# Moving the stores' issue to SyncE, and other work to ScalarE, in a chain of five gather-and-sum passes

## Chip, core and metric

The kernel runs on one core of one Trainium2 chip. The metric is the time of one execution on the device in microseconds (us). The engines are TensorE (PE in the rows; PEld is its weight load), VectorE (DVE), ScalarE (ACT), GpSimd (POOL) and SyncE (SP). Each has its own in-order queue of instructions; a row with a q after the engine's name (SPq, ACTq) is an instruction of that queue which does no arithmetic, such as the issue of a DMA.

## The reference

`x` is 100000 x 64, with 50000 edges `src -> dst` (`dst` sorted), a type of 0 to 7 and a weight for each edge. Four residual layers follow each other, each on `h = max(layernorm(x), 0)`:

```
x = x + sage(sage(h))            # two layers: relu(h W_self + mean over edges of h[src] W_neigh + b)
x = x + segment_sum(h[edge_index[1]], edge_index[0])       # as gathered the other way round
x = x + relu(sum over r of segment_sum((h[src] W_r) where type == r) + h W_loop^T)
x = x + segment_sum(h[src] * weight, dst)
return x
```

The layernorm has no scale or shift: it subtracts the row's mean and divides by sqrt(variance + 1e-5).

## The kernel before

A first part, `place_edges`, sorts and tabulates the edges and, beside that, makes the first norm and product. Then `phase` is called five times, as A and B (the two sage layers), C (second layer, with norms), D (the relational layer) and E (the last). Each handles some 208 slots. A slot is 128 x 4 nodes (a tile of 128 partitions x 256 numbers, 128 KB) and at most two chunks of 128 edges.

In each phase GpSimd gathers the 392 chunks by indirect DMAs (L672), eight to a group, into `far`. Per slot, VectorE multiplies the gathered rows by one-hots of the node's column, `hot`, into `spread` (L870). A second one-hot, `place`, says which partition an edge goes to: in A, B and D VectorE makes it by one compare (L861); in C and E (`BY_ACT`) ScalarE makes it by three `Abs` (L758) and one `Relu` (L763). TensorE multiplies `place` by `spread` into `ps_sum` (L699, in C and E after the residual tile at L696), and VectorE adds the result into `agg` (L934). Further steps by phase:

- A: mean and own term (L951, L959), transposes (L712), product with both weights (L719 for the bias, L721), copied out by ScalarE (L810). Two tiles are stored per slot, `Y` and `S`.
- B: mean, own term, and residual (L970). SP fetches two tiles per slot, `hb` and `xb`; one is stored.
- C: the norm of the gathered rows, a group at a time (L880 to L901), and the norm of the new block, two slots at a time: `total`, `centre`, `squares`, `variance`, `root`, `reciprocal`, and `last` (L1011, one VectorE instruction over 128 x 512). The new block is stored as `X` and its norm as `H`, the latter by `store_normed`.
- D: gathered rows by type, transposed (L732) and multiplied (L741); `h W_loop` from a transposed tile (L712, L804, L692). SP fetches two tiles and stores one.
- E: as C without the block norm; the edge's weight is folded into `hot`.

The order of work on each engine is a list of (function, slots ahead), handed to `steps`. One pass of an engine's loop (`Fori`) holds four slots, and a slot's buffers come back every four. Who waits for whom is written by hand with `until`. The stores are in ScalarE's list in A, B, C and E, and in SP's in D. A store or fetch is a load of the block's number from a table in SBUF into a register (`value_load`), its range check, a wait, and the DMA.

Of the kernel before, what the change touches and what calls it, by code (L numbers as in the profile page):

```python
# [5 lines left out]
N, D, E, REL = 100000, 64, 50000, 8  # L6
C, K, U = 4, 3, 4
# [4 lines left out]
G = 8  # L12
# [11 lines left out]
PC = 16  # L24
NP = NB * BLK // (128 * PC)
FREED = 1024
BY_ACT = ("C", "E",)
FAR = 1.0e6
EPS = 1e-5
ROUND = float(3 << 22)  # L30
# [454 lines left out]
def phase(nc, io, keepers, tag, a, rows_of, h_of, x_of, weights, bias, x_to, h_to,  # L485
          degrees=False, weighted=False, relational=False, sage=False, norm=True, edge_norm=False, chained=False):

    with ExitStack() as ctx:
# [10 lines left out]
        by_act = tag in BY_ACT  # L499
# [54 lines left out]
        taken, primed = sem(q("slot_taken")), sem(q("primed"))  # L554
        gathered, landed = S("gathered"), sem(q("landed"))
        if edge_norm:
            edge_total, edge_centred, edge_squared, edge_varied, edge_rooted, edge_inverse, edge_scaled = (
                sem(q(n)) for n in ("edge_total", "edge_centred", "edge_squared", "edge_varied", "edge_rooted", "edge_inverse", "edge_scaled"))
        if degrees:
            clamped, inverse = S("clamped"), S("inverse")  # L560
        if relational:
# [63 lines left out]
        def store(eng):  # L625

            def stage(n, u, r):
                b = eng.value_load(ids[0:1, 1, bass.ds(n, 1)], min_val=0, max_val=NB + U - 1)  # L628
                until(eng, added[u] if chained else mixed[u], r + 1)
                if bias:  # L630
                    for k in range(2):
                        eng.dma_start(view(io[h_to[k]])[bass.ds(b, 1), :, :].rearrange("b p w -> (b p) w"), made[:, u, k, :]).then_inc(stored[u], 16)
                for t, src in () if bias else ((x_to, xn), (None if norm else h_to, hn)):
                    if t is not None:
                        eng.dma_start(view(io[t])[bass.ds(b, 1), :, :].rearrange("b p w -> (b p) w"), src[:, u, :]).then_inc(stored[u], 16)  # L635
            return stage
# [11 lines left out]
        @block.sync  # L648
        def _(sp):
            def fetch_block(t, dst, arrived, used, first_only=False):  # L650
                def stage(n, u, r):
                    b = sp.value_load(ids[0:1, 3 if first_only else 0, bass.ds(n, 1)], min_val=0, max_val=NB + U)
                    until(sp, used[u], r)
                    sp.dma_start(dst[:, u, :], view(io[t])[bass.ds(b, 1), :, :].rearrange("b p w -> (b p) w")).then_inc(arrived[u], 16)
                return stage

            own_ahead, x_ahead = lead if relational else 5, 8 if chained else norm_lead + 3
            steps(sp, [*([(fetch_block(h_of, hb, own_in, turn_out if relational else whole, relational), own_ahead)] if own else []),
                       *([(fetch_block(x_of, xb, x_in, summed if chained else mixed, chained), x_ahead)] if x_of else []),
                       *([(store(sp), 0)] if relational else [])])  # L660
            if relational:
                land(sp, stored, n_out, 0)
            if own:
                land(sp, own_in, 1, own_ahead)
            if x_of:
                land(sp, x_in, 1, x_ahead)
# [15 lines left out]
        def _(pe):  # L682
# [32 lines left out]
            def product(n, u, r):  # L715
                until(pe, turn_out[u], r + 1)
                v, c = before(u, r, 2)
                until(pe, mixed[v], c)
                nc.tensor.matmul(ps_mix[u % 2][:, :], keepers["ones3"][:, :], keepers[bias][:, :], start=True, stop=False, skip_group_check=True)  # L719
                for j in range(2):  # L720
                    mm = nc.tensor.matmul(ps_mix[u % 2][:, j * 256:(j + 1) * 256], turned[:, u % 2, j, :],  # L721
                                          keepers[weights][:, :, :, :].rearrange("p c s d -> p (c s d)"), start=False, stop=(j == 1), skip_group_check=True)
                mm.then_inc(product_made[u], 1)


# [17 lines left out]
                mm.then_inc(messages, 1)  # L743

            if relational:
                steps(pe, [(transpose, 13, "pair"), (front, 5), (multiply, 12, "pair"), (turn, 6)])
            elif bias:
                steps(pe, [(product, 1), (turn, 2), (front, 5)])
            else:
                steps(pe, [(front, 5)])  # L750

        @block.scalar
        def _(act):
# [17 lines left out]
            def root(n, u, r):  # L771
                if u % 2 == 1:
                    until(act, varied[u // 2], r + 1)
                    nc.scalar.activation(st[:, 2, u - 1:u + 1, :], st[:, 1, u - 1:u + 1, :], ACT.Sqrt, bias=eps[:, :], scale=1.0 / D).then_inc(rooted[u // 2], 1)

            def kinds_evacuate(m, u, r):
                until(act, kinds_turned, m + 1)
                act.sem_inc(taken, 1)
                until(act, messages, m - 1)
                nc.scalar.activation(kind_turned[:, u % 2, :, :], ps_kind[u % 2][:, :, :], ACT.Copy).then_inc(kinds_out, 1)  # L780
# [8 lines left out]
            def edge_squares(g):  # L789
                until(act, edge_centred, g + 1)  # L790
                act.sem_inc(taken, 1)
                until(act, edge_varied, g)
                nc.scalar.activation(edge_sq[:, :, :], far[:, bass.ds(g * G + 1, G), 0:D], ACT.Square).then_inc(edge_squared, 1)  # L793

            def edge_root(g):
                until(act, edge_varied, g + 1)
# [15 lines left out]

            of_edges = [(edge_squares, 14, "group"), (edge_root, 11, "group")] if edge_norm else []
            if relational:
                steps(act, [(kinds_evacuate, 13, "pair"), (evacuate, 6), (receive, 12, "pair"), *([(placing, 7)] if by_act else [])])
            elif norm:
                steps(act, [(root, 1), (squares, 2), (placing, 7), *of_edges, (store(act), 2), (store_normed(act), 0)])
            elif bias:
                steps(act, [(activate, 1), (evacuate, 2), *([(placing, 7)] if by_act else []), (store(act), 0)])
            elif sage:  # L820
                steps(act, [*([(placing, 7)] if by_act else []), (store(act), 0)])
            else:
                steps(act, [(placing, 7), *of_edges, (store(act), 2)])
            if chained:
                land(act, stored, 1, 2)
                if norm:
                    land(act, h_stored, 1, 0)
            elif not relational:
                land(act, stored, n_out, 0)

        @block.vector
        def _(dve):
# [64 lines left out]

            def edge_scale(g):
                until(dve, edge_inverse, g + 1)
                rows = far[:, bass.ds(g * G + 1, G), 0:D]  # L900
                v.scalar_tensor_tensor(out=rows, in0=rows, scalar=0.0, in1=edge_st[:, 0, 3, :].unsqueeze(2).to_broadcast([128, G, D]),  # L901
                                       op0=ALU.max, op1=ALU.mult).then_inc(edge_scaled, 1)
                if isinstance(g, int) and g == NG - 1:
                    dve.wait_ge(edge_scaled, NG)
                    dve.sem_inc(edge_scaled, FREED)
# [82 lines left out]
            def centre(n, u, r):  # L988
                if u % 2 == 1:
                    until(dve, totalled[u // 2], r + 1)  # L990
                    v.scalar_tensor_tensor(out=cd2(xc, u), in0=wide2(0, u), scalar=1.0 / D, in1=cd2(xn, u),
                                           op0=ALU.mult, op1=ALU.add).then_inc(centred[u // 2], 1)

# [5 lines left out]
            def reciprocal(n, u, r):  # L999
                if u % 2 == 1:  # L1000
                    until(dve, rooted[u // 2], r + 1)
                    v.reciprocal(st[:, 3, u - 1:u + 1, :], st[:, 2, u - 1:u + 1, :]).then_inc(inverted[u // 2], 1)

            def last(n, u, r):
                if u % 2 == 1:
                    until(dve, inverted[u // 2], r + 1)
                    dve.sem_inc(taken, 1)
                    until(dve, h_stored[u - 1], r * 16)
                    dve.sem_inc(taken, 1)
                    until(dve, h_stored[u], r * 16)  # L1010
                    v.scalar_tensor_tensor(out=cd2(hn, u), in0=cd2(xc, u), scalar=0.0, in1=wide2(3, u),  # L1011
                                           op0=ALU.max, op1=ALU.mult).then_inc(normed[u // 2], 1)

            if degrees:
                v.memset(far[:, 0:1, :], 0.0).then_inc(primed, 1)
# [32 lines left out]
            if degrees:  # L1048
                steps(dve, [*([(relate, 8)] if relates else []), (add_up, 3), (clamp, 3), (add_own, 2), (invert, 3), (average, 3), (spreading, 5)])
            elif relational:  # L1050
                steps(dve, [(kinds, 14, "pair"), (add_up, 3), (choose, 10, "pair"), (mix, 1), (spreading, 5)])
            elif norm:
                steps(dve, [*([(relate, 8)] if relates else []), *early, (centre, 2), (variance, 1), (add_up, 3), *late, (total, 3), (reciprocal, 0), (last, 0), (spreading, 5)])
            elif sage:
                steps(dve, [(add_up, 3), (mix, 1), (average, 3), (add_own, 2), (spreading, 5)])
            else:
                steps(dve, [*([(relate, 8)] if relates else []), *early, (add_up, 3), *late, (spreading, 5)])
# [125 lines left out]
```

## Time and profile before

| | us |
|---|---|
| median of 3 runs (lowest to highest) | 4757.09 (4745.98 to 4758.61) |
| the profiled execution | 4764.02 |
| its span, first to last instruction | 4762.2 |
| tables and first product, phases A to E, by the trace | 1141, 646, 689, 842, 839, 605 |

The chip ran one core with a mean granted TensorE clock of 0.874. The stages are cut where the first instruction of a phase starts, and what an engine does in a stage is to be read beside the length of that stage, since a share of the whole span mixes stages with different limits.

### The profile page before, as it was taken

The page shows a single profiled execution, that of the slowest core. Times are in us where ns is not written, and L with a number is a line of the kernel's source. Part 1 is how long each engine was busy: PE and PEld are TensorE (multiplying, and loading weights), DVE is VectorE, ACT ScalarE, POOL GpSimd, SP SyncE. Part 2 cuts the span into 40 slices and gives each one's busy share as a digit, 9 for nine tenths or more (in the row PEclk, how much of TensorE's full clock was granted, in tenths as well). Part 3 has the DMA queues.
Part 4 walks back from the last instruction along what each step waited for, and adds up shares of the span by engine and source line. Part 5 has one row for each costly group of instructions (what it writes and reads, how often), then busy time and mean ns, then how long its engine had stood idle before and what let it go on. Part 6 is the DMA issues. An engine that isn't in the chain of part 4 may idle for free. (4 is left out here: it accounts for less than half of the span.)

```text
span 4762.2 us, 96046 instructions
## 1 busy us (share of the span) xinstructions
PE 3403.8 (71%) x16137; PEld 2469.3 (52%) x16137; DVE 3514.3 (74%) x9598; ACT 1459.8 (31%) x3623; POOL 3077.8 (65%) x2754
## 2 busy tenths in 40 slices
PE   4888888812999994555545656565899999657777
PEld 3444444411777773333334444443788888545556
DVE  6888888832999986877877888886677777556665
ACT  1222222200333220000005555554333333156666
POOL 2777777777777707888837777300888881077772
PEclk9777777755999997988888898988999999979999
DMA  1222222201555544555543444333344443334444
GB/s 41 90 94 85 91 93 85 85 11 44 159 159 159 160 136 116 147 142 143 145 122 105 125 126 124 111 103 100 99 126 124 126 125 109 101 92 123 121 121 116
DMA packets 536419, 533.48 MB, mean 112 GB/s; under 512 B 107794, under 2 KB 485906, under 8 KB 536340
## 3 DMA queue, kind: packets, MB, share of 16 engines
q1 hardware_dynamic: 255284, 252.16, 17.6%
q10 hardware_dynamic: 193248, 214.52, 12.8%
q0 software_dynamic: 87808, 66.01, 8.0%
q14 instruction: 61, 0.50, 0.0%
q8 instruction: 18, 0.29, 0.0%
HBM read 288.61 MB, written 243.70 MB: 112 GB/s over the span
## 5 line engine op out<-in xcount | busy, mean ns | idle before, releaser
L672 POOL DMA_INDIRECT far<-X,edges x784 | 836.2, 1067 | 509.2 <-POOLq L48 270.8
L672 POOL DMA_INDIRECT far<-Y,edges x784 | 919.5, 1173 | 357.3 <-issue 227.1
L672 POOL DMA_INDIRECT far<-H,edges x392 | 516.3, 1317 | 414.7 <-POOLq L48 295.4
L699 PE MATMUL B_ps_sum<-B_spread,B_place 128*128 128x256 f32 x1278 | 378.6, 440 | 312.2 <-issue 147.6
L152 POOL DMA_INDIRECT placed_dst<-load,row x392 | 401.7, 1025 | 189.6 <-issue 119.3
L699 PEld LDWEIGHTS B_ps_sum<-B_spread,B_place 128*128 128x128 f32 x1278 | 258.1, 216 | 432.6 <-issue 256.6
L152 POOL DMA_INDIRECT placed_src<-load,row x392 | 402.6, 1027 | 119.5 <-issue 119.5
L351 DVE SCALAR_TENSOR_TENSOR junk<-iota,blk,acc 128x208 f32<-128x208 f32 x784 | 333.5, 426 | 155.8 <-PE acc L213 133.7
L699 PE MATMUL A_ps_sum<-A_spread,A_place 128*128 128x260 f32 x1278 | 318.0, 385 | 155.3 <-DVE A_spread L870 154.2
L696 PE MATMUL C_ps_sum<-C_xb,ident 128*128 128x256 f32 x418 | 160.8, 470 | 356.2 <-DVE C_spread L870 229.7
L699 PE MATMUL C_ps_sum<-C_spread,C_place 128*128 128x256 f32 x1254 | 358.0, 429 | 0.0
L699 PE MATMUL E_ps_sum<-E_spread,E_place 128*128 128x256 f32 x1278 | 331.1, 398 | 0.0
L699 PEld LDWEIGHTS A_ps_sum<-A_spread,A_place 128*128 128x128 f32 x1278 | 227.9, 192 | 181.8 <-issue 154.4
L699 PE MATMUL D_ps_sum<-D_spread,D_place 128*128 128x256 f32 x1278 | 313.1, 381 | 0.0
L696 PEld LDWEIGHTS C_ps_sum<-C_xb,ident 128*128 128x128 f32 x418 | 71.9, 213 | 447.6 <-issue 446.9
L193 PE MATMUL rows<-w_sage,turned 128*128 128x256 f32 x784 | 302.0, 522 | 0.0
L211 PE MATMUL acc<-block_hot,not_before 128*128 128x208 bf16 x782 | 230.3, 310 | 94.7 <-DVE junk L351 85.7
L699 PEld LDWEIGHTS C_ps_sum<-C_spread,C_place 128*128 128x128 f32 x1254 | 271.3, 216 | 46.7
L696 PE MATMUL E_ps_sum<-E_xb,ident 128*128 128x256 f32 x426 | 148.3, 431 | 184.2 <-DVE E_spread L870 144.2
L699 PEld LDWEIGHTS E_ps_sum<-E_spread,E_place 128*128 128x128 f32 x1278 | 257.6, 202 | 39.7
L912 DVE TENSOR_TENSOR D_by_kind<-far,D_kind 128x512 f32 (+1 forms) x196 | 135.6, 692 | 187.2 <-PE D_ps_kind L732 168.0
L758 ACT ACTIVATE E_apart<-iota,base 128x128 f32<-128x128 f32 x645 | 211.8, 391 | 144.6 <-issue 143.7
(247 smaller groups left out, 7881.6 us busy)
## 6 DMA issues: line engine op xcount, KB each, us to landing
D_hb<-H SPq DMA_DIRECT2D x216, 128.0 KB
E_xb<-X SPq DMA_DIRECT2D x216, 128.0 KB
A_hb<-S SPq DMA_DIRECT2D x213, 128.0 KB
B_hb<-S SPq DMA_DIRECT2D x213, 128.0 KB
D_xb<-X SPq DMA_DIRECT2D x213, 128.0 KB
B_xb<-in_x SPq DMA_DIRECT2D x212, 128.0 KB
C_xb<-X SPq DMA_DIRECT2D x212, 128.0 KB
out_x<-E_agg ACTq DMA_DIRECT2D x210, 128.0 KB
```

Source lines behind the costliest of these rows:

```text
L152: nc.gpsimd.indirect_dma_start(out=io["tab"][a], out_offset=bass.IndirectOffsetOnAxis(ap=row[:, a, t:t + 1], axis=0), in_=load[a][:, t, :] ...
L193: mm = nc.tensor.matmul(out[:, k * 256:(k + 1) * 256], turned0[:, 2 * q + k, :], keepers["sage0"][:, :, :, :].rearrange("p c s d -> p (c s ...
L211: nc.tensor.matmul(acc[a][:, 0:NBP], not_before[:, :], hot[a][:, (c - 1) % G, :], start=False, stop=True, skip_group_check=True)
L351: v.scalar_tensor_tensor(out=junk[a][:, :], in0=iota[:, :], scalar=blk[a][:, bass.ds(t, 1)], in1=acc[a][:, 0:NBP], op0=ALU.is_equal, op1=A ...
L672: nc.gpsimd.indirect_dma_start(out=far[:, c + 1, 0:D], out_offset=None, in_=io[rows_of][0:NB * BLK, :], in_offset=bass.IndirectOffsetOnAxi ...
L696: nc.tensor.matmul(p[:, 0:W], ident[:, :], xb[:, u, :], start=True, stop=False)
L699: mm = nc.tensor.matmul(p[:, 0:sums], place[:, u, k, :], rows.rearrange("p c d -> p (c d)"), start=(k == 0 and not relational and not chai ...
L758: d = nc.scalar.activation(apart[:, u % 2, k, :], iota[:, 0:128], ACT.Abs, bias=base[:, bass.ds(n, 1), k:k + 1].rearrange("p a k -> p (a k)"))
L912: v.tensor_tensor(by_kind[:, u % 2, :, :].rearrange("p k (r d) -> p k r d", d=D), far[:, bass.ds(m * 2 + 1, 2), 0:D].unsqueeze(2).to_broad ...
```

## The change

Stores are issued by SP in every phase, behind its fetches, where before they were issued by ScalarE in A, B, C and E. `B` joins `BY_ACT`, so ScalarE makes B's `place`. In A the bias product is 256 columns wide (the half that holds the bias) where it was 512, and it follows the two weight products where it preceded them. In C and E the inverse deviation of the edge norm multiplies `hot` (four columns per chunk) where it multiplied `far` (64 columns per chunk), and the clip at zero is a `Relu` by ScalarE. In C, `last` is eight `Relu` activations of 64 columns by ScalarE, each with its row's scale from `st`, where it was one instruction by VectorE. In D, `turn` and `evacuate` run seven slots ahead where they ran six.

```diff
-BY_ACT = ("C", "E",)
+BY_ACT = ("B", "C", "E",)
...
+                       (store(sp), 2 if chained else 0), *([(store_normed(sp), 0)] if norm else [])])
+            land(sp, stored, n_out if not norm else 1, 2 if chained else 0)
+            if norm:
+                land(sp, h_stored, 1, 0)
...
-                nc.tensor.matmul(ps_mix[u % 2][:, :], keepers["ones3"][:, :], keepers[bias][:, :], start=True, stop=False, ...)
                 for j in range(2):
...
+                mm = nc.tensor.matmul(ps_mix[u % 2][:, :].rearrange("p (c s d) -> p c s d", s=2, d=D)[:, :, 1, :], keepers["ones3"][:, :],
+                                      keepers[bias][:, :].rearrange("p (c s d) -> p c s d", s=2, d=D)[:, :, 1, :], start=False, stop=True, ...)
...
-                steps(pe, [(transpose, 13, "pair"), (front, 5), (multiply, 12, "pair"), (turn, 6)])
+                steps(pe, [(transpose, 13, "pair"), (front, 5), (multiply, 12, "pair"), (turn, 7)])
...
+            def last(n, u, r):
+                if u % 2 == 1:
+                    until(act, inverted[u // 2], r + 1)
+                    act.sem_inc(taken, 1)
+                    until(act, h_stored[u - 1], r * 16)
+                    act.sem_inc(taken, 1)
+                    until(act, h_stored[u], r * 16)
+                    for w in (u - 1, u):
+                        for c in range(C):
+                            h = nc.scalar.activation(hn[:, w, c * D:(c + 1) * D], xc[:, w, c * D:(c + 1) * D], ACT.Relu, scale=st[:, 3, w, c:c + 1])
+                    h.then_inc(normed[u // 2], 1)
...
+                nc.scalar.activation(rows, rows, ACT.Relu).then_inc(edge_clipped, 1)
...
-                steps(act, [(root, 1), (squares, 2), (placing, 7), *of_edges, (store(act), 2), (store_normed(act), 0)])
+                steps(act, [(root, 1), (squares, 2), (last, 0), (placing, 7), *of_edges])
...
-                v.scalar_tensor_tensor(out=rows, in0=rows, scalar=0.0, in1=edge_st[:, 0, 3, :].unsqueeze(2).to_broadcast([128, G, D]),
-                                       op0=ALU.max, op1=ALU.mult).then_inc(edge_scaled, 1)
+                picks = hot[:, bass.ds(g * G + 1, G), :]
+                v.tensor_tensor(picks, picks, edge_st[:, 0, 3, :].unsqueeze(2).to_broadcast([128, G, C]), ALU.mult).then_inc(edge_scaled, 1)
```

VectorE's `centre` in C waits in addition for `normed` of the pair before, since `xc` is now read by ScalarE.

## Rows read from the trace of the kernel before

**Rows 1.** Phases A to E: window, length, busy us by engine, clock, DMA share, GB/s.

```profile
1141.00:1787.00 646.00, 617.63 (x2743) 440.67 (x2743) 580.31 (x1702) 182.62 (x419) 417.00 (x392) 0.98 0.51 148
1787.00:2476.00 689.00, 378.56 (x1278) 258.15 (x1278) 535.54 (x1271) 0.00 (x0) 502.49 (x392) 0.87 0.49 139
2476.00:3318.00 842.00, 481.27 (x1672) 343.23 (x1672) 642.03 (x1388) 427.67 (x1147) 427.69 (x392) 0.87 0.39 112
3318.00:4157.00 839.00, 737.07 (x4910) 656.38 (x4910) 600.92 (x1445) 264.88 (x802) 516.25 (x392) 0.98 0.41 115
4157.00:4762.00 605.00, 425.97 (x1704) 330.98 (x1704) 356.19 (x673) 359.21 (x958) 408.46 (x392) 0.91 0.42 114
```

**Rows 2.** Stores: ns min/median/max of the issue, first and last start.

```profile
L632 ACTq DMA_DIRECT2D Y<-A_made x208: 338/343/356, 1180.5 to 1783.6; - x104
L632 ACTq DMA_DIRECT2D S<-A_made x208: 393/394/561, 1180.9 to 1784.0; - x104
...
L635 ACTq DMA_DIRECT2D X<-B_xn x208: 338/338/344, 1820.0 to 2469.1; - x104
...
L635 ACTq DMA_DIRECT2D X<-C_agg x206: 338/338/372, 2526.9 to 3312.5; - x103
...
L635 ACTq DMA_DIRECT2D out_x<-E_agg x210: 338/343/380, 4209.1 to 4758.9; - x105
...
L635 ACTq DMA_DIRECT2D out_x<-E_agg x34: 343/343/380, 4684.6 to 4758.9; - x34
```

**Rows 3.** Waits of SP's queue, phases A to E: total, times, longest.

```profile
SPq L654 <- DVE A_whole_sum L959: 347.8, 195, 24.6
...
SPq L654 <- DVE B_whole_sum L959: 173.3, 111, 21.8
...
SPq L654 <- PE C_ps_sum L699: 569.1, 206, 36.1
...
SPq L654 <- DVE D_xn L970: 13.8, 50, 0.7
...
SPq L654 <- PE E_ps_sum L699: 325.8, 212, 36.7
```

**Rows 4.** Timeline of SP's queue late in D: start, us, what.

```profile
4085.42 0.36 SPq L635 DMA_DIRECT2D X<-D_xn  x1
...
4088.94 0.36 SPq L635 DMA_DIRECT2D X<-D_xn  x1
...
4092.46 0.36 SPq L635 DMA_DIRECT2D X<-D_xn  x1
...
4096.63 0.36 SPq L635 DMA_DIRECT2D X<-D_xn  x1
```

**Rows 5.** Timeline of SP's queue in B.

```profile
2004.97 0.33 SPq L654 DMA_DIRECT2D B_hb<-S  x1
2006.06 0.33 SPq L654 DMA_DIRECT2D B_xb<-in_x  x1
```

**Rows 6.** Gathers of phases B and E: ns min/median/max, first and last start.

```profile
L672 POOL DMA_INDIRECT far<-Y,edges x392: 940/1100/2614, 1787.9 to 2408.6; - x196
...
L672 POOL DMA_INDIRECT far<-X,edges x392: 940/945/2563, 4158.1 to 4684.8; - x196
```

**Rows 7.** Groups of instructions by form: busy us, mean ns, idle before.

```profile
L861 DVE TENSOR_TENSOR B_place<-base,B_behind 128x384 f32<-128x384 f32 x213 | 118.7, 557 | 1.1 <-issue 1.1
...
L719 PE MATMUL A_ps_mix<-b,ones 3*128 3x512 bf16 x209 | 80.3, 384 | 0.0
...
L793 ACT ACTIVATE C_edge_sq<-far 128x512 f32 x44 | 27.0, 613 | 0.0
```

**Rows 8.** Waits in C and in D: total us, times, longest.

```profile
ACT C_st L774 <- issue: 296.7, 100, 3.3
...
PE D_ps_sum L692 <- ACT D_turned L804: 52.6, 204, 0.7
```

**Rows 9.** Timeline in D: two activations of 64 columns, by ScalarE.

```profile
3699.89 0.51 ACT L785 ACTIVATE far<-D_ps_msg,D_not_upper 128x64 f32 x2
```

More of the change, by code:

```diff
@@ L556, in phase @@
         if edge_norm:
-            edge_total, edge_centred, edge_squared, edge_varied, edge_rooted, edge_inverse, edge_scaled = (
-                sem(q(n)) for n in ("edge_total", "edge_centred", "edge_squared", "edge_varied", "edge_rooted", "edge_inverse", "edge_scaled"))
+            edge_total, edge_centred, edge_squared, edge_clipped, edge_varied, edge_rooted, edge_inverse, edge_scaled = (
+                sem(q(n)) for n in ("edge_total", "edge_centred", "edge_squared", "edge_clipped", "edge_varied", "edge_rooted", "edge_inverse", "edge_scaled"))
         if degrees:
@@ L659, in _ @@
                        *([(fetch_block(x_of, xb, x_in, summed if chained else mixed, chained), x_ahead)] if x_of else []),
-                       *([(store(sp), 0)] if relational else [])])
-            if relational:
-                land(sp, stored, n_out, 0)
+                       (store(sp), 2 if chained else 0), *([(store_normed(sp), 0)] if norm else [])])
+            land(sp, stored, n_out if not norm else 1, 2 if chained else 0)
+            if norm:
+                land(sp, h_stored, 1, 0)
             if own:
@@ L718, in product @@
                 until(pe, mixed[v], c)
-                nc.tensor.matmul(ps_mix[u % 2][:, :], keepers["ones3"][:, :], keepers[bias][:, :], start=True, stop=False, skip_group_check=True)
                 for j in range(2):
-                    mm = nc.tensor.matmul(ps_mix[u % 2][:, j * 256:(j + 1) * 256], turned[:, u % 2, j, :],
-                                          keepers[weights][:, :, :, :].rearrange("p c s d -> p (c s d)"), start=False, stop=(j == 1), skip_group_check=True)
+                    nc.tensor.matmul(ps_mix[u % 2][:, j * 256:(j + 1) * 256], turned[:, u % 2, j, :],
+                                     keepers[weights][:, :, :, :].rearrange("p c s d -> p (c s d)"), start=(j == 0), stop=False, skip_group_check=True)
+                mm = nc.tensor.matmul(ps_mix[u % 2][:, :].rearrange("p (c s d) -> p c s d", s=2, d=D)[:, :, 1, :], keepers["ones3"][:, :],
+                                      keepers[bias][:, :].rearrange("p (c s d) -> p c s d", s=2, d=D)[:, :, 1, :], start=False, stop=True, skip_group_check=True)
                 mm.then_inc(product_made[u], 1)
@@ L792, in edge_squares @@
                 until(act, edge_varied, g)
-                nc.scalar.activation(edge_sq[:, :, :], far[:, bass.ds(g * G + 1, G), 0:D], ACT.Square).then_inc(edge_squared, 1)
+                rows = far[:, bass.ds(g * G + 1, G), 0:D]
+                nc.scalar.activation(edge_sq[:, :, :], rows, ACT.Square).then_inc(edge_squared, 1)
+                until(act, edge_squared, g + 1)
+                act.sem_inc(taken, 1)
+                nc.scalar.activation(rows, rows, ACT.Relu).then_inc(edge_clipped, 1)
             def edge_root(g):
@@ L814, in _ @@
             if relational:
-                steps(act, [(kinds_evacuate, 13, "pair"), (evacuate, 6), (receive, 12, "pair"), *([(placing, 7)] if by_act else [])])
+                steps(act, [(kinds_evacuate, 13, "pair"), (evacuate, 7), (receive, 12, "pair"), *([(placing, 7)] if by_act else [])])
             elif norm:
-                steps(act, [(root, 1), (squares, 2), (placing, 7), *of_edges, (store(act), 2), (store_normed(act), 0)])
+                steps(act, [(root, 1), (squares, 2), (last, 0), (placing, 7), *of_edges])
             elif bias:
[L819 to L829, printed above, removed]
+                steps(act, [(activate, 1), (evacuate, 2), *([(placing, 7)] if by_act else [])])
+            elif by_act:
+                steps(act, [(placing, 7), *of_edges])
         @block.vector
@@ L899, in edge_scale @@
                 until(dve, edge_inverse, g + 1)
-                rows = far[:, bass.ds(g * G + 1, G), 0:D]
-                v.scalar_tensor_tensor(out=rows, in0=rows, scalar=0.0, in1=edge_st[:, 0, 3, :].unsqueeze(2).to_broadcast([128, G, D]),
-                                       op0=ALU.max, op1=ALU.mult).then_inc(edge_scaled, 1)
+                dve.sem_inc(taken, 1)
+                until(dve, edge_clipped, g + 1)
+                picks = hot[:, bass.ds(g * G + 1, G), :]
+                v.tensor_tensor(picks, picks, edge_st[:, 0, 3, :].unsqueeze(2).to_broadcast([128, G, C]), ALU.mult).then_inc(edge_scaled, 1)
                 if isinstance(g, int) and g == NG - 1:
@@ L990, in centre @@
                     until(dve, totalled[u // 2], r + 1)
+                    dve.sem_inc(taken, 1)
+                    until(dve, normed[u // 2], r)
                     v.scalar_tensor_tensor(out=cd2(xc, u), in0=wide2(0, u), scalar=1.0 / D, in1=cd2(xn, u),
@@ L1002, in reciprocal @@
                     v.reciprocal(st[:, 3, u - 1:u + 1, :], st[:, 2, u - 1:u + 1, :]).then_inc(inverted[u // 2], 1)
[L1004 to L1012, printed above, removed]
             if degrees:
@@ L1052, in _ @@
             elif norm:
-                steps(dve, [*([(relate, 8)] if relates else []), *early, (centre, 2), (variance, 1), (add_up, 3), *late, (total, 3), (reciprocal, 0), (last, 0), (spreading, 5)])
+                steps(dve, [*([(relate, 8)] if relates else []), *early, (centre, 2), (variance, 1), (add_up, 3), *late, (total, 3), (reciprocal, 0), (spreading, 5)])
             elif sage:
```

## The prediction

> **What bounds the kernel now.** I read the stages first, since the change touches five of them differently [rows 1]. In A TensorE is busy 618 of 646 us, and VectorE 580, so A runs at TensorE's pace. In B no compute engine is near full, but GpSimd is busy 502 us of 689 and its gathers run until 2409 of a stage that ends at 2476 [rows 1, 6]: B follows the gathers, then VectorE for a short rest. In D TensorE is busy 737 of 839. In C the leader by busy time is VectorE (642 of 842), and that misleads. ScalarE shows 428 us of work, but the wait view has its square root ready and delayed by "issue" for 296.7 us in 100 places, about 3 us at a time [rows 8]. "Issue" means that the engine's own queue was doing something else, and there that is three stores in a row. So C runs at the pace of ScalarE's queue, DMA issues included. E follows its gathers until 4685 [rows 6] and then ScalarE's queue.
>
> The pace of each phase comes from its stores [rows 2]. From the first to the last, A took 603.1 us for 207 steps, 2.91 us each; B 649.1 for 207, 3.14; C 785.6 for 205, 3.83; E 549.8 for 209, 2.63.
>
> **The queue that receives the stores.** SP does no arithmetic, so its row of busy time is missing from the page, and its load has to be worked out: pace less waits. I leave out the one long wait at a phase's start [rows 3]. A: 347.8 - 24.6 = 323.2 us waited of 603.1, so 1.35 us of work per step for one fetch. B: 151.5 waited of 649.1, 2.40 us of work for two fetches. C: 533.0 of 785.6, 1.23 us for one. E: 289.1 of 549.8, 1.25 us for one. In D, where SP already has two fetches and a store per slot, it waited for D's own work only 13.8 us in 50 places: it is nearly full there.
>
> What one more DMA costs SP shows late in D, where SP waits for nothing [rows 4]: from store to store (three DMAs) 3.52 us, so 1.17 each, and 4.17 us once in four steps, where the loop turns. Its mean step is (3 x 3.52 + 4.17)/4 = 3.68 us. Only 0.33 us of each 1.17 is the DMA instruction; the rest is the load of the block's number, its check and the wait. The low bound is 1.09, between the two fetches of a slot in B [rows 5].
>
> Here a rule of the Trainium skill can be weighed. Its page "DMA: Bandwidth & Descriptors", section "Issuing engines are not separate DMA queues", says that issuing from several engines only saves the sequencer's time for starting DMAs, which is usually small beside the DMA itself. By that the choice of queue would hardly matter; by the rows of D it is 3.5 us of every slot, and the trace disagrees for this kernel.
>
> **B, the term that decides.** SP's step becomes 2.40 + 1.17 = 3.57 us against a pace of 3.14. (With 1.09 it is 3.49, with D's full step 3.68.) Its fetches may run only four or five slots ahead, so it cannot work in advance, and 207 steps x (3.57 - 3.14) = +89 us; bounds 207 x 0.35 = +72 and 207 x 0.54 = +112. VectorE loses 213 x 0.557 = 119 us of work with L861 [rows 7], from 535 to 417 us. ScalarE was empty in B and gets three `Abs` and one `Relu` per slot. In E it has that beside the stores and edge work in 2.63 us per slot, so it fits in 3.57. Both lie beside SP's work and are worth nothing on the path. What is late next is `xb` and `hb`: VectorE will wait for the fetches and for the store that frees `xn`, four slots later.
>
> **C.** SP's step becomes 1.23 + 2 x 1.17 = 3.57 us (per pair of slots: two fetches, two `X`, two `H`); bounds 1.23 + 2 x 1.09 = 3.41 and D's 3.68. ScalarE loses its stores and gains the eight activations. Two of 64 columns together take 0.51 us, each some 0.31, so they start 0.20 apart [rows 9]: eight take 0.31 + 7 x 0.20 = 1.7 us, 2.5 if none overlap. Over 102 pairs that is 174 to 256 us, and the edges' `Relu` is 49 x 0.61 = 30 us, priced like the square of the same tile [rows 7]. 428 + 174 + 30 = 632 us over 205 slots is 3.1 us per slot, 3.5 at the upper bound. VectorE loses `last`, a pass over 128 x 512, and most of one per group, so its 642 us fall well under that. The nearest limit is thus SP at 3.57, with ScalarE close behind, and they wait on each other: `store_normed` holds SP until `last` is done, and the fetch and the `X` store of the next slots queue behind it. I take 3.60: 205 x (3.83 - 3.60) = -47 us. Bounds: -86 (3.41), and +10 if two nearly full queues that wait for each other make 3.88.
>
> **A.** SP's step: 1.35 + 1.17 + 0.44 for the second tile (its issue starts 0.4 us after the first and is 0.05 us longer [rows 2]) = 2.96 us, against 2.91. TensorE's saving is at most half of 0.384 us per slot [rows 7], so its pace would be 2.72 to 2.8, and SP takes the lead: 207 x 0.05 = +10 us. Bounds -20 (SP does not bind, half the matmul gained) and +18 (3.0).
>
> **D.** With `turn` one slot earlier TensorE no longer waits for ScalarE's copy, 52.6 us in all [rows 8]. But SP's slack is only 13.8 us [rows 3], so I take -12, bounds -14 and 0.
>
> **E.** During the gathers SP's 1.25 + 1.17 = 2.42 us fits into 2.63. VectorE's smaller edge scaling may shorten some gathers; I take -3. After the gathers ScalarE made 33 steps in 74.3 us, 2.25 each [rows 2]; SP makes them in 2.42, +6. Sum +3, bounds -6 and +10.
>
> **Sum.** 89 - 47 + 10 - 12 + 3 = +43 us on the profiled execution's 4764, so 4807; that execution was 7 us above the median of the runs, so 4800 us against 4757.
>
> **The rivals.**
> *SP does not set the pace of B* (the other side). B would then keep to its gathers, and these may get faster: an indirect DMA takes 0.94 us at best and 1.28 in the mean [rows 1, 6], so as much as 392 x 0.34 = 133 us of stretching lies in B, and L861 is the operation that goes. L861 is 0.56 of VectorE's 2.51 us per slot, 22%, and that share of 133 is -29; the 24 slots after the last gather would take 1.96 us each for 2.51, -13. With A -20, C at ScalarE's 3.2 (205 x 0.63 = -129) and D without TensorE's wait, -52, that is -243, 4514 us. The page "SBUF — State Buffer", section "SBUF: two separate sides", says that a VectorE operation with two SBUF inputs and a GpSimd operation that reads SBUF block each other; L861 has two such inputs, and the stretched gathers of B agree, without proving it. Against this rival stand SP's 13.8 us in D and 3.52 us per three DMAs. It decides only if SP's step in B is below 3.14 us. 5 in 100.
> *SP's step is a little shorter.* B and C hang on the same price with nearly equal counts: with a step s in both, B + C is 412 s - 1434 us, and with the other terms the change is even near s = 3.48. With 1.09 us per DMA everywhere, B is +72, C -86, A -6, D -12 and E 0: -32, 4725 us. That price shows only between two fetches of one slot [rows 5]. 12 in 100.
> *C gives nothing back,* since ScalarE's eight activations and SP's stores wait for each other: +43 + 47 = +90, 4847 us. For it: ScalarE's bound 3.5 against SP's 3.57. 20 in 100.
> *The forecast,* SP sets the pace in A, B and C, with B's loss above C's gain: 63 in 100.
>
> **How the numbers follow.** A difference under 0.3% (14 us) is about what this measurement cannot tell from none. From the cases: slower 0.76, most of the forecast and the third rival; same 0.11 and faster 0.13, from the first two rivals and the forecast's lower edge. The range goes from 4745, into the short-step case, to 4860, the third rival with B at its upper bound. The forecast's own range is 4775 to 4830.
>
> **What would show it.** SP's waits in B near zero outside its start, and stores in B 3.5 to 3.7 us apart, also after the last gather, where they were 2.5. VectorE in B waiting for DMAs or SP's queue. B longer by 70 to 110 us, C shorter by 20 to 70, A and E nearly as before, D with TensorE's wait for L804 gone and its length hardly changed. I am wrong if SP still waits over 50 us in B after its start, if C stays above 3.75 us per slot, or if A shortens by 15 us.

## The result, and the profile after

The changed kernel takes 4839.38 us (median of 4 runs, 4838.84 to 4843.72) against 4757.85 for the kernel before in the same measurement: a ratio of 1.0178, 95% interval 1.016 to 1.0196. It is slower, by about 80 us, nearly twice the 43 us that I had forecast. The profiled execution took 4838.84 us, 75 more than the one before (4764.02 us).

By phases of the two profiled executions, each from the start of its one-hot `hot` to that of the next phase:

| us | tables | A | B | C | D | E |
|---|---|---|---|---|---|---|
| before | 1143 | 645 | 689 | 842 | 839 | 604 |
| after | 1139 | 677 | 792 | 804 | 825 | 600 |
| difference | -3 | +31 | +103 | -38 | -14 | -4 |
| forecast | 0 | +10 | +89 | -47 | -12 | +3 |

The stores of the changed kernel, one row per phase, answer to [rows 2]: nanoseconds of the issue (min/median/max), first and last start.

```profile
L632 SPq DMA_DIRECT2D Y<-A_made x208: 332/333/375, 1173.8 to 1810.6; - x104
...
L635 SPq DMA_DIRECT2D X<-B_xn x208: 355/356/359, 1850.7 to 2601.5; - x104
...
L635 SPq DMA_DIRECT2D X<-C_agg x206: 332/332/360, 2659.7 to 3403.9; - x103
...
L635 SPq DMA_DIRECT2D X<-D_xn x208: 355/356/364, 3468.5 to 4230.9; - x104
```

Divided by 207 steps (205 in C), A's pace is 3.08 us per step (2.91 before), B's 3.63 (3.14), C's 3.63 (3.83) and D's 3.68. Four phases with quite different arithmetic now run at the step of one queue: 3.6 to 3.7 us where SP issues three DMAs per slot, 3.08 in A, where two of its three share one load. The waits of SP's queue say the same, beside [rows 3] (total us, times, longest):

```profile
SPq L654 <- DVE A_whole_sum L970: 26.3, 2, 24.7
...
SPq L654 <- DVE B_whole_sum L970: 22.2, 1, 22.2
...
SPq L654 <- PE C_ps_sum L700: 47.0, 5, 35.9
...
SPq L654 <- ACT D_turned L822: 34.6, 4, 27.7
SPq L654 <- DVE D_xn L981: 5.1, 2, 4.0
```

What is left is, for the most part, the long wait at each phase's start. B's 151.5 us of waiting inside the phase are gone. The timeline of SP's queue late in B, after the last gather, where the kernel before made a step in 2.5 us (22 in 54.7 us):

```profile
2551.04 0.36 SPq L635 DMA_DIRECT2D X<-B_xn  x1
2552.23 0.33 SPq L654 DMA_DIRECT2D B_hb<-S  x1
2553.32 0.33 SPq L654 DMA_DIRECT2D B_xb<-in_x  x1
2554.49 0.36 SPq L635 DMA_DIRECT2D X<-B_xn  x1
...
2558.01 0.36 SPq L635 DMA_DIRECT2D X<-B_xn  x1
```

From store to store it takes 3.45 and 3.52 us, with 1.19, 1.09 and 1.17 between the DMAs. The phases A to D of the changed kernel, in the columns of [rows 1], and then some waits in B and D (total us, times, longest):

```profile
1139.00:1816.00 677.00, 610.06 (x2743) 444.67 (x2743) 582.35 (x1702) 182.77 (x420) 415.55 (x393) 0.98 0.48 141
1816.00:2607.00 791.00, 412.63 (x1278) 275.24 (x1278) 448.06 (x1056) 302.46 (x860) 389.83 (x392) 0.83 0.42 121
2607.00:3412.00 805.00, 477.30 (x1672) 351.96 (x1672) 546.19 (x1290) 644.36 (x2012) 395.14 (x393) 0.87 0.40 117
3412.00:4237.00 825.00, 738.35 (x4912) 656.88 (x4912) 601.21 (x1446) 265.16 (x803) 446.36 (x393) 0.97 0.41 117
```

```profile
DVE B_xn L981 <- DMA B_xb<-in_x: 115.3, 76, 2.1
...
DVE B_xn L981 <- DMA X<-B_xn: 60.6, 55, 1.9
...
PE D_ps_turn L713 <- DMA D_hb<-H: 34.7, 45, 2.0
```

In B no compute engine is busy for more than 57% of the phase, and `mix` waits for the fetch and for the store that frees its buffer. In D the wait of L692 for ScalarE's copy [rows 8] is gone, and TensorE now waits for `hb`, 34.7 us where it waited 52.6 for the copy. SP, which waits for hardly anything, issues that fetch late: about two thirds of the stall moved to it. The gathers of B became faster, against [rows 6], without any use for it:

```profile
L673 POOL DMA_INDIRECT far<-Y,edges x392: 940/946/2562, 1815.9 to 2324.1; - x196
```

They end at 2324 and the phase at 2607.

### The profile page after: what moved, and what is told of

It is laid out like the page before. It is cut to its first block and busy times, and to the rows that moved or that the text cites. A ratio compares the mean times of both kernels' runs of the same rounds, so it can differ in the third digit from the quotient of the medians.

```text
span 4837.1 us, 98875 instructions
## 1 busy us (share of the span) xinstructions
PE 3438.5 (71%) x16139; PEld 2503.3 (52%) x16139; DVE 3308.8 (68%) x9282; ACT 1991.7 (41%) x5397; POOL 2843.5 (59%) x2754
## 5 line engine op out<-in xcount | busy, mean ns | idle before, releaser
L673 POOL DMA_INDIRECT far<-X,edges x784 | 787.8, 1005 | 780.3 <-POOLq L48 542.0
L673 POOL DMA_INDIRECT far<-Y,edges x784 | 806.0, 1028 | 389.8 <-issue 229.8
L673 POOL DMA_INDIRECT far<-H,edges x392 | 446.1, 1138 | 409.4 <-POOLq L48 290.2
L700 PE MATMUL B_ps_sum<-B_spread,B_place 128*128 128x256 f32 x1278 | 412.6, 470 | 378.0 <-issue 276.4
L700 PEld LDWEIGHTS B_ps_sum<-B_spread,B_place 128*128 128x128 f32 x1278 | 275.2, 230 | 515.1 <-issue 476.7
L828 ACT ACTIVATE A_made<-A_ps_mix 128x512 f32<-128x512 f32 x209 | 124.9, 597 | 453.2 <-PE A_ps_mix L723 406.5
L765 ACT ACTIVATE B_place<-B_apart 128x384 f32<-128x384 f32 x215 | 112.4, 523 | 471.6 <-PE B_ps_sum L700 469.2
L822 ACT ACTIVATE D_turned<-D_ps_turn 128x256 f32<-128x256 f32 x215 | 82.6, 384 | 517.8 <-PE D_ps_turn L713 517.8
L981 DVE SCALAR_TENSOR_TENSOR B_xn<-B_whole_sum,B_xb 128x256 f32<-128x256 f32 x209 | 88.8, 425 | 289.4 <-DMA B_xb<-in_x 115.3
```

What stands on the lines that cost most here:

```text
L673: nc.gpsimd.indirect_dma_start(out=far[:, c + 1, 0:D], out_offset=None, in_=io[rows_of][0:NB * BLK, :], in_offset=bass.IndirectOffsetOnAxi ...
L700: mm = nc.tensor.matmul(p[:, 0:sums], place[:, u, k, :], rows.rearrange("p c d -> p (c d)"), start=(k == 0 and not relational and not chai ...
L765: nc.scalar.activation(place[:, u, :, :], apart[:, u % 2, :, :], ACT.Relu, bias=1.0, scale=-1.0).then_inc(placed[u], 1)
L822: nc.scalar.activation(turned[:, u % 2, :, :], ps_turn[u % len(ps_turn)][:, :, :], ACT.Copy if relational else ACT.Relu).then_inc(turn_out ...
L828: nc.scalar.activation(made[:, u, :, :].rearrange("p s (c d) -> p c s d", d=D), ps_mix[u % 2][:, :].rearrange("p (c s d) -> p c s d", s=2, ...
L981: v.scalar_tensor_tensor(out=xn[:, u, :], in0=rest, scalar=0.0, in1=xb[:, u, :], op0=ALU.max, op1=ALU.add).then_inc(mixed[u], 1)
```

## The experiments

Times are medians; the kernel before took 4760 us beside the first four, 4759 beside the next four and the last three. Paces and lengths of phases are worked out from the stores and first instructions, as above.

### The stores alone (e1)

```diff
-                       *([(store(sp), 0)] if relational else [])])
+                       (store(sp), 2 if chained else 0), *([(store_normed(sp), 0)] if norm else [])])
```

The stores leave ScalarE's lists, and all else is as before.

> The kernel before with nothing changed but the stores, which SP issues in every phase. Theory 1, SP's queue sets the pace: A 3.08 us per step, B 3.63, C 3.6 to 3.7, as in the changed kernel, D 3.75 as before (turn stays six ahead), E about 2.6. In all 31 + 103 - 30 + 0 + 0 = about +100 us, 4860. Theory 2, ScalarE's one-hots (three Abs and a Relu per slot, behind TensorE) slow B: B keeps 3.14 here, and the total is about 4757 + 31 - 30 = 4760.

Measured 4856.42 us, ratio 1.0205 (1.0182 to 1.0227). A took 3.08 us per step, B 3.62, C 3.64, D 3.75, E 2.62. The move of the stores, by itself, makes B's whole loss, A's whole loss and nearly all of C's gain (35 us of 38). B's first and last store:

```profile
L635 SPq DMA_DIRECT2D X<-B_xn x208: 355/356/359, 1849.5 to 2599.7; - x104
```

B's one-hots are not made by ScalarE in this kernel, and B is as long as in the changed one (791.6 and 791.7 us), so theory 2, that they slow B, falls. All the other edits together are worth about -17 us, 13 of them in D.

### Stores of A and B back by ScalarE (e2)

```diff
+ACT_STORES = ("A", "B")
...
-                       (store(sp), 2 if chained else 0), *([(store_normed(sp), 0)] if norm else [])])
+                       *([] if tag in ACT_STORES else [(store(sp), 2 if chained else 0), *([(store_normed(sp), 0)] if norm else [])])])
...
+                steps(act, [*([(placing, 7)] if by_act else []), *of_edges, *stores])
```

> The changed kernel with the stores of A and B back in ScalarE's list; C, D and E as changed. Theory 1: A falls from 3.08 to TensorE's 2.80 us per step, B from 3.63 to its gathers, 3.0 (between 2.8 and 3.14, since L861 is gone from VectorE), the rest stays: 4839 - 58 - 130 = about 4650. Theory 2, ScalarE's one-hots slow B: B stays near 3.6 and only A gains, about 4780.

Measured 4628.96 us, ratio 0.972 (0.9696 to 0.9745). B fell from 792 to 599 us, 2.71 per step, with ScalarE making the one-hots and issuing the stores. That is more than I expected from theory 1, and faster than the kernel before by 89 us: with SP's queue relieved, B does have a gain in the change. A went only to 2.99 us per step, not to 2.80.

### Stores of A, B, D and E by ScalarE (e3)

```diff
-ACT_STORES = ("A", "B")
+ACT_STORES = ("A", "B", "D", "E")
```

> As the run before, and D's and E's stores issued by ScalarE too, so that SP keeps only C's. Theory 1: D falls from SP's 3.68 us per step to TensorE's 3.4 to 3.45 (D's first slots ran so in the changed kernel), E stays near 2.6 and ends as before: another -50 us, about 4600. If DMA traffic and not its issue limited D, D would stay at 3.68: about 4650.

Measured 4560.11 us, ratio 0.9585 (0.9564 to 0.9606). D fell from 825 to 752 us, 3.32 per step; E stayed at 600. The same DMAs with the same bytes go out, so it was not the traffic. SP now has time to wait for its data, 195 us in 187 places, where it waited 5.1 in the changed kernel. No run has D's stores by ScalarE and `turn` six slots ahead, so how much of the 72 us hangs on the slot's distance is not shown; with SP's stores it was worth 13 (e1 against the changed kernel).

```profile
SPq L655 <- DVE D_xn L989: 195.0, 187, 4.0
```

### One load for both fetches in B (e4)

```diff
+            def fetch_both(n, u, r):
+                b = sp.value_load(ids[0:1, 0, bass.ds(n, 1)], min_val=0, max_val=NB + U)
+                for t, dst, arrived, used in ((h_of, hb, own_in, whole), (x_of, xb, x_in, mixed)):
+                    until(sp, used[u], r)
+                    sp.dma_start(dst[:, u, :], ...).then_inc(arrived[u], 16)
```

> The changed kernel, where in B the two fetches of a slot share one load and check of the block's number (both four slots ahead); same DMAs and bytes, all issued by SP. Theory 1, the queue's instructions are the price: SP's step loses some 0.65 us, 3.63 to 2.98, B then runs at about 3.0 to 3.1: -110 us, about 4730. Rival, the DMAs of fetches and stores hold each other up on one queue: B stays at 3.6, 4839.

Measured 4730.67 us, ratio 0.9942 (0.9921 to 0.9964). B's pace went from 3.63 to 3.04 us, with all three DMAs per slot still on SP. So the price is in the instructions around the DMA, and the rival, DMAs that hold each other up on one queue, falls. B was 124 us shorter and the kernel 109: C, D and E, which this edit does not touch, were 9, 7 and 3 us longer, for a reason that stays open. SP's queue in B of e4:

```profile
2007.02 0.34 SPq L661 DMA_DIRECT2D B_hb<-S  x1
2007.46 0.38 SPq L661 DMA_DIRECT2D B_xb<-in_x  x1
2008.69 0.36 SPq L635 DMA_DIRECT2D X<-B_xn  x1
2009.88 0.33 SPq L661 DMA_DIRECT2D B_hb<-S  x1
```

A second DMA without a load of its own starts 0.44 us after the first, one with a load and check 1.2 us after. SP still sets B's pace here (1.7 us of waits after the start), 0.33 us per step above e2.

### The bias product of A (e5, e6)

Both start from e3. Its A, at 2.99 us per step, was slower than the kernel before (2.91), although its stores stand where they stood then.

```diff
+                nc.tensor.matmul(ps_mix[u % 2][:, :], keepers["ones3"][:, :], keepers[bias][:, :], start=True, stop=False, ...)
...
+                mm = nc.tensor.matmul(ps_mix[u % 2][:, :], keepers["ones3"][:, :], keepers[bias][:, :], start=False, stop=True, ...)
```

The first line, ahead of the weight products, is e5; the second, behind them, is e6; both have all 512 columns.

> As the run with the stores of A, B, D and E by ScalarE, and A's bias product as in the kernel before: 512 columns, ahead of the weight products. That run's A took 2.99 us per step, though its stores are where they were in the kernel before (2.92). Theory 1, the bias edit lengthens TensorE's step: A back to 2.92, -16 us, about 4544. Theory 2, it shortens TensorE's step by some 0.1 us as I had forecast, and something else is slow in A: A at 3.1, about 4580.

> As the run with the stores of A, B, D and E by ScalarE, with the bias product behind the weight products as in the change, but over all 512 columns. If the place costs time and the width saves it, A is at 3.0 plus 0.1 us per step, +20 us, about 4580. If the half width itself (blocks of 64 columns) costs, A falls to 2.92, about 4545.

Measured 4545.61 us, ratio 0.9549 (0.9536 to 0.9562), for e5 and 4556.49, 0.9577 (0.9564 to 0.959), for e6. A took 2.91 us per step in e5 and 2.99 in e6. The place behind the weight products costs 0.08 us per step, 16 us; the half width saves nothing that can be measured. The same 500 us of A (1200 to 1700) in the columns of [rows 1], e5 and then e3:

```profile
1200.00:1700.00 500.00, 500.00 (x2234) 357.48 (x2233) 468.32 (x1375) 149.91 (x344) 370.36 (x348) 1.00 0.56 158
```

```profile
1200.00:1700.00 500.00, 483.51 (x2172) 351.22 (x2171) 461.88 (x1335) 145.56 (x334) 354.99 (x345) 1.00 0.56 154
```

With the bias first TensorE has no gap at all; with the bias last and narrow it has 16 us of them, and gets through fewer products (2172 against 2234). What opens the gaps is not settled. In the changed kernel SP's 3.08 us covers all of it.

### B's one-hot by VectorE again (e7)

```diff
-BY_ACT = ("B", "C", "E",)
+BY_ACT = ("C", "E",)
```

> As the run with the stores of A, B, D and E by ScalarE, with B's one-hot place by VectorE again (L861). In that run B fell to 2.71 us per step, below the 3.14 of the kernel before. Theory 1, VectorE's one-hots held up GpSimd's gathers: B back to about 3.1, mean gather of B 1.28 us where it is 1.0 now, +85 us, about 4645. Theory 2, it was ScalarE's and SP's queues: B stays at 2.7, about 4560.

Measured 4647.85 us, ratio 0.9761 (0.9747 to 0.9774). B went back to 3.11 us per step, +83 us on e3. Phase B in e3 and then in e7 (the fifth busy time is GpSimd's, which does nothing but the gathers there):

```profile
1799.00:2399.00 600.00, 370.71 (x1278) 257.73 (x1278) 438.23 (x1057) 323.58 (x860) 415.17 (x392) 0.89 0.59 160
```

```profile
1802.00:2485.00 683.00, 376.79 (x1278) 257.05 (x1278) 535.02 (x1270) 0.00 (x0) 496.66 (x392) 0.87 0.50 140
```

GpSimd's busy time over 392 gathers is 1.06 us each without the one-hot's compare (L861 of the kernel before) and 1.27 with it, together 81 of the 83 us. One VectorE instruction of 0.56 us per slot, on an engine that had time to spare, stretched two gathers per slot by 0.2 us each. But the price is not fixed to the instruction: in e1 VectorE makes the same one-hot, and there, at SP's 3.62 us per step, the gathers took 1.07 us each, against 0.99 in the changed kernel without it. VectorE was busy for 80% of the gathers' time in e7 and for 72% in e1; why the price differs by so much is open. The Trainium skill's page "SBUF — State Buffer", section "SBUF: two separate sides", says that a VectorE operation with two SBUF inputs and a GpSimd operation that reads SBUF block each other. These rows agree, if the indirect DMA, which takes its row numbers from `edges` in SBUF, counts as such an operation (1.27 us with the compare, 1.06 without); they show the stretching, not the lock.

### C's last step by VectorE again (e8)

```diff
-                steps(act, [(root, 1), (squares, 2), (last, 0), (placing, 7), *of_edges, *stores])
+                steps(act, [(root, 1), (squares, 2), (placing, 7), *of_edges, *stores])
...
-                steps(dve, [..., (total, 3), (reciprocal, 0), (spreading, 5)])
+                steps(dve, [..., (total, 3), (reciprocal, 0), (last, 0), (spreading, 5)])
```

> As the run with the stores of A, B, D and E by ScalarE, with last in C by VectorE in one instruction again. SP still issues C's three DMAs per slot. Theory 1, SP sets C's pace: C stays at 3.63 us per step, total 4560 within 10. Theory 2, ScalarE's eight activations relieve VectorE on the path: C rises towards the 3.83 of the kernel before, about 4600.

Measured 4564.41 us, ratio 0.9592 (0.9579 to 0.9605), against 0.9585 for e3: no difference. C stayed at 3.62 us per step. So the eight activations bought nothing while SP set the pace.

### SP's step in C made shorter (e9, e10, e11)

e9 and e11 start from e5, e10 from e9 with `last` by VectorE.

```diff
+                    eng.load(block_registers[u], ids[0:1, 1, bass.ds(n, 1)])
+                    b = eng.snap(block_registers[u], min_val=0, max_val=NB + U - 1)
...
+                        b = eng.snap(block_registers[w], min_val=0, max_val=NB + U - 1)
...
+                steps(act, [(root, 1), (squares, 2), (last, 0), (placing, 7), *of_edges, (store_normed(act, lambda u: (u - 1,)), 0)])
```

The first three lines are in e9 and e10: the store of X keeps the block's number in a register, and the store of H takes it from there. The last is e11.

> As the run with the bias product first (stores of A, B, D and E by ScalarE), and in C the store of X keeps its block's number in a register, from which the store of H two slots later takes it: same three DMAs per slot by SP, one load fewer. Theory 1, SP's instructions set C's pace: SP's step falls from 3.63 us to 3.0 to 3.2, C then runs at ScalarE's 3.2 to 3.4, -50 to -80 us, about 4480. Theory 2, the mutual waits of ScalarE and SP around last set C's pace: C stays at 3.6, 4545.

> As the run with C's kept block numbers, with last in C by VectorE in one instruction. Now SP no longer covers it. If ScalarE is C's limit there (644 us busy of 805 in the changed kernel), relieving it of 175 us brings C to VectorE's 3.1 to 3.2 us per step, faster by another 20 us or so. If VectorE and its waits are the limit, C is slower than with last by ScalarE, 3.4 to 3.6.

> As the run with the bias product first, and in C the H store of the first slot of each pair is issued by ScalarE, so SP issues 2.5 DMAs per slot. SP's step falls to 3.07 us, ScalarE gains half a store per slot (about 0.5 us of its queue). If the queues' instructions alone set the pace, C falls from 3.63 to about 3.5, -25 us, 4520.

Measured: e9 4497.04 us, ratio 0.946 (0.9443 to 0.9477), C at 3.39 us per step; e10 4452.14, 0.9355 (0.9343 to 0.9368), C at 3.18; e11 4516.09, 0.949 (0.9477 to 0.9503), C at 3.53. Again one load fewer per slot moves the whole phase, here by 0.23 us per step, until ScalarE is the fullest queue. The edit does a little more than that: the store of X, which still loads its number, came 1.00 us after the fetch where it came 1.21 us after it in the changed kernel (means of 200), so some instructions around that load went too. SP waits again in C of e9, 150 us in 75 places, and in e11, 137 us in 51: neither is bound by it. And with SP out of the way `last` can be judged: by ScalarE C takes 756 us (e9), by VectorE 711 (e10). The whole of C in e9 and then in e10:

```profile
2385.00:3140.00 755.00, 457.93 (x1672) 339.30 (x1672) 539.43 (x1286) 639.89 (x2012) 397.15 (x392) 0.90 0.44 125
```

```profile
2386.00:3096.00 710.00, 452.45 (x1672) 331.39 (x1672) 606.44 (x1387) 453.02 (x1196) 434.89 (x392) 0.90 0.46 133
```

VectorE's one pass adds 67 us to VectorE and takes 187 us from ScalarE, which is then no longer the fullest engine. e10 is the fastest kernel of the study, 6.5% under the kernel before.

## Why the prediction was wrong, point by point

**What bounds the kernel.** Right in A, B and C. TensorE sets A's pace (no gap at all in e5), the gathers B's (e7), and C became shorter as soon as ScalarE lost its stores (e1). In D I named TensorE and called SP nearly full; SP was the nearer limit, as e3 shows with 72 us. E was not tested by itself.

**The price of a DMA on SP.** 1.17 us each, as read late in D, is what the changed kernel shows (1.19, 1.09, 1.17 in B), and e4 shows that most of it is the load and check. Of the 1.17 us, 0.33 to 0.36 are the DMA instruction. The Trainium skill's page "DMA: Bandwidth & Descriptors", section "Issuing engines are not separate DMA queues", calls the issue usually small beside the DMA; in e1 it decides the pace of three phases, and the measurement counts.

**SP's step, the failed term.** I took SP's load per step as pace less waits and added the new DMAs. That gave 2.96 us in A, 3.57 in B and 3.57 in C; measured are 3.08, 3.63 and 3.63. The sum was 0.06 us too low in B and C and 0.12 in A. In B of the changed kernel the store starts 1.17 us after the fetch of `xb`, as priced, and the two other distances, with the loop's turn in them, add up to 2.46 us (means of 198 steps), where pace less waits had given 2.40: there the old part was mis-sized. In A the two new issues took 1.66 us for my 1.61 and the rest 1.42 for my 1.35. Why pace less waits came out low is open. D's full stretch gave 3.68 for three DMAs; I had it in the rows and used it as an upper bound only. In B and C it would have been 0.05 us too long, but the whole sum would have come to +82 (B +112, C -31) and not +43. B came out 14 us longer than forecast (12 of them are 207 x 0.06) and A 21; A's +31 lies outside its own bounds of -20 to +18, which I had drawn too close. C would have lost as much as B, but I had already allowed 0.03 us for mutual waits there, so C was 9 us off. E's -4 against +3 and the tables' -3 go the other way. Together: 21 + 14 + 9 - 2 - 7 - 3 = 32 us, the difference between the forecast's 43 and the profiled 75. The time lies inside the range, and the three signs of being wrong stayed away, but the change was sized at little more than half of what it was.

**Small or covered edits.** B's one-hots cost nothing in the changed kernel, as costed, and `last` and the edge norm together moved C by less than 3 us (e1). The eight activations took 205 us in C, 2.0 per pair, between my 1.7 and 2.5:

```profile
L787 ACT ACTIVATE C_hn<-C_xc,C_st 128x64 f32<-128x64 f32 x816 | 205.4, 334 | 69.0 <-DVE C_st L1015 65.7 <-issue 2.7
```

In A I let the bias edit save up to 0.19 us per step, half of the product; e5 and e6 show the opposite sign, +0.08, which SP's step hid.

**D.** TensorE's 53 us of waiting for the copy went, 35 came back as waiting for `hb`, D gained 14 us, and SP's slack was the limit, as said; in e3, with SP relieved, the waiting for `hb` is gone too.

**The rivals.** The first rival, that SP does not set B's pace, did not occur, but its sizes can now be compared, since e3 is nearly that kernel outside C: B -89 us (I had -42), D -87 (-52), A +16 (-20). The part that I undersized was L861: I gave it 29 us of the gathers' stretching, by its share of VectorE's time, and 13 after them, and it was worth 83. In C the same rival had ScalarE at 3.2 us per step; with SP out of the way it came to 3.39 (e9). The second rival, a shorter step of SP, fell: 3.63 us was longer than forecast. The third, that C gives nothing back, fell too: C gained 38.

## What to carry to other kernels

An engine that does no arithmetic has no busy row, and a queue that takes over DMA issues can become the pace of every phase that it serves; add up its issues per step. Where a stretch exists in which it already waits for nothing, put that stretch's full step beside pace less waits: here the two (3.68 and 3.57) enclosed the 3.63 that came in B and C, and A's margin of 0.05 was thinner than the gap between the two. Here a further DMA from a register that was already loaded cost 0.44 us of the queue, and one with its own load and check 1.17. A cover hides bad edits as well as good ones: with SP out of the way three edits of the same set turned out to be a good one (B's one-hots, -83 us), a poor one (`last`, +45) and a bad one (the bias behind its products, +16).

## What was not expected of the hardware

- An instruction of VectorE with two SBUF inputs stretched the indirect DMAs of GpSimd far beyond its share: the mean gather in B took 1.27 us with L861 (e7) and 1.06 without (e3), at best 0.94. At SP's slower step it took 1.07 with it (e1) and 0.99 without (the changed kernel).
- Moving the bf16 bias product of 512 columns behind the fp32 weight products (four passes per step in the trace) made TensorE's step longer by 0.08 us, and halving it to 256 columns in blocks of 64 did not shorten the step (2.99 in both), though the product by itself took 0.28 us where it had taken 0.38.
- ScalarE's queue made B's one-hots and issued a store per slot within e2's step of 2.71 us, while SP's queue, with no arithmetic at all, needs 3.63 us for three DMAs.
